# Two-layer transformer kernel: second layer's gate, low-rank and value projections in one matrix product of 168 columns

### Which function is being tuned?

```python
def _L1_attn_ref(x, Wq, Wk, Wv, Wo):
    q = (x @ Wq.T).reshape(B, T, H, Dh)
    k = (x @ Wk.T).reshape(B, T, H, Dh)
    v = (x @ Wv.T).reshape(B, T, H, Dh)
    ...
    scores = jnp.einsum('bhqd,bhkd->bhqk', q, k) * scale
    scores = jnp.where(causal[None, None], -jnp.inf, scores)
    attn = jax.nn.softmax(scores, axis=-1).astype(v.dtype)
    out = jnp.einsum('bhqk,bhkd->bhqd', attn, v)
    return out @ Wo.T

def _L1_ffn_ref(hidden_states, gate_W, gate_b, wi_W, wi_b, wo_W, wo_b, lora_A, lora_B):
    x = hidden_states
    logits = jnp.einsum('bsd,ed->bse', x, gate_W) + gate_b
    top1 = jnp.argmax(jax.nn.softmax(logits, axis=-1), axis=-1)
    base = jnp.einsum('bsd,fd->bsf', x, wi_W) + wi_b
    for i in range(lora_A.shape[0]):
        lora = jnp.einsum('bsr,fr->bsf', jnp.einsum('bsd,rd->bsr', x, lora_A[i]), lora_B[i])
        inter = jax.nn.relu(base + lora)
        expert_out = jnp.einsum('bsf,df->bsd', inter, wo_W) + wo_b
        out = out + (top1 == i)[..., None] * expert_out
    return out

x = L0_attn_x
xn = _layernorm(x); x = x + layer 0 attention(xn) + layer 0 feed-forward(xn)
xn = _layernorm(x); x = x + _L1_attn_ref(xn, ...) + _L1_ffn_ref(xn, ...)
```

### What does the change do?

The weights of gate (8 columns), low rank (32) and values (128) lie side by side, and one product per tile of 128 positions gives all 168 columns, in step 4. Three tiles fill X (504 of 512 columns), and the fourth lies in G[0]. VectorE copies the values to V in step 6, ahead of the last stages of the gate, where it copied them in step 11; what reads tiles out of PSUM there has two instructions, one per bank. G[0] is in use until then, so that hidden piece 1 is begun in step 5 and hidden piece 0 in step 8 (before: 0 in step 5, 1 in step 6); the transposes of the low-rank part move from step 8 to 9, and the pair of hidden pieces is ended in step 10 where it was in step 9. No general work is left in step 6. V has four buffers, as it is now written earlier.

```diff
--- before.py
+++ after.py
@@ -45,9 +45,10 @@
     ("fc1", D), ("w1", HID), ("w2", HID), ("fc2", D),
     ("down", HID), ("lora_b", HID),
 ]
+GA = E1 + E1 * RANK
+
 PARAMS1 = [
-    ("wq", D), ("wk", D), ("wv", D), ("wo", D),
-    ("ga", E1 + E1 * RANK), ("gate_b", NT * E1), ("wi", HID), ("wi_b", NC), ("wof", HID),
+    ("wq", D), ("wk", D), ("wo", D), ("ga_wv", GA + D), ("gate_b", NT * E1), ("wi", HID), ("wi_b", NC), ("wof", HID),
     ("wo_b", S),
 ]
 
@@ -722,7 +723,7 @@
         masks = {n: sb(n, [P, 2, P], BF16) for n in ("mask_qk", "mask_qk_swap", "mask_kq", "mask_kq_swap")}
         ident_swap = sb("ident_swap", [P, P], BF16)
         Q, K = sb("Q", [P, 3, NH // 2, S], BF16), sb("K", [P, 3, NH // 2, S], BF16)
-        V = sb("V", [P, 3, NT, NH, VW])
+        V = sb("V", [P, 4, NT, NH, VW])
         E = sb("E", [P, 2, 5120])
         xn, xnT = sb("xn", [P, NT, D]), sb("xnT", [P, S])
         rope = sb("rope", [P, 2, 2, S])
@@ -747,8 +748,8 @@
         G = [GB[:, 0, :], GB[:, 1, :]]
 
         set_ok, dset_ok, rstd_ok, xn_ok = sem("set_ok"), sem("dset_ok"), sem("rstd_ok"), sem("xn_ok")
-        xT_ps, xT_ok, q_ps, k_ps, rope_ok, v_ps, v_ok = (sem("xT_ps"), sem("xT_ok"), sem("q_ps"), sem("k_ps"),
-                                                         sem("rope_ok"), sem("v_ps"), sem("v_ok"))
+        xT_ps, xT_ok, q_ps, k_ps, rope_ok, v_ok = (sem("xT_ps"), sem("xT_ok"), sem("q_ps"), sem("k_ps"),
+                                                         sem("rope_ok"), sem("v_ok"))
         raw_ok, swap_in = sem("raw_ok"), [sem("q_swap_in"), sem("k_swap_in")]
         ga_ps, low_ps, lowT_ok, hid_ps, hid_ok, ffn_ps, ffn_ok = (sem("ga_ps"), sem("low_ps"), sem("lowT_ok"), sem("hid_ps"),
                                                                   sem("hid_ok"), sem("ffn_ps"), sem("ffn_ok"))
@@ -798,7 +799,7 @@
         SPLIT_AT = {4: (0, 0), 5: (0, 1), 6: (0, 2), 7: (0, 3), 8: (1, 0), 9: (1, 1), 10: (1, 2), 11: (1, 3)}
 
 
-        BEGUN_AT, HIDDEN_AT = {5: 0, 6: 1, 11: 2, 13: 3}, {9: (0, 1), 14: (2, 3)}
+        BEGUN_AT, HIDDEN_AT = {5: 1, 8: 0, 11: 2, 13: 3}, {10: (0, 1), 14: (2, 3)}
         FFN = [(i, c) for i in range(NT) for c in range(NC)]
         FFN_AT = {15: FFN[0:4], 16: FFN[4:5], 18: FFN[5:9], 19: FFN[9:13], 0: FFN[13:16]}
 
@@ -850,6 +851,14 @@
                 return u, 2, UN - SHIFT + k, 1, on[4]
             j, n = divmod(k - SHIFT, UN)
             return (t, j - 1, n, j % 2, on[3]) if j else (u, 3, n, 0, on[4])
+
+
+        GV = GA + D
+
+        def gate_values(lo, width):
+
+            return [(slice(0, NT - 1), X[:, 0:(NT - 1) * GV].rearrange("p (t c) -> p t c", c=GV)[:, :, lo:lo + width]),
+                    (slice(NT - 1, NT), G[0][:, 0:GV].rearrange("p (t c) -> p t c", c=GV)[:, :, lo:lo + width])]
 
         def value_quad_of(j, t, u, on):
             return [(u, 2, on[4]), (u, 3, on[4]), (t, 0, on[3]), (t, 1, on[3])][j]
@@ -1175,7 +1184,7 @@
 
                             store_parts(act, s.back(2), 1)
                             load_stack(act, s.back(2), 1)
-                    if k == 8 and on[1]:
+                    if k == 9 and on[1]:
                         act.wait_ge(low_ps, a.i + 1)
                         nc.scalar.activation(lowT[:, :], X[:, :], ACT.Copy).then_inc(lowT_ok, 1)
                     for c in HIDDEN_AT.get(k, ()) if on[1] else ():
@@ -1275,7 +1284,7 @@
                 w = S - kb * P
                 for h in range(4):
                     c = ECOL[(h, kb)]
-                    mm = pe.matmul(AVB[32 * h:32 * h + VW, kb * P:S], V[:, t.par, kb, 4 * q + h, :], E[:, buf, c:c + w],
+                    mm = pe.matmul(AVB[32 * h:32 * h + VW, kb * P:S], V[:, t.i % 4, kb, 4 * q + h, :], E[:, buf, c:c + w],
                                    start=(kb == 0), stop=(kb == NT - 1))
                 if kb == NT - 1:
                     mm.then_inc(av_ps, 1)
@@ -1304,25 +1313,25 @@
                         pe.wait_ge(ffn_ok, a.i)
                     if on[3]:
                         pe.wait_ge(mT_ok, t.i + 1)
+                    pe.wait_ge(raw_ok, 2 * a.i + 1)
                     for i in range(NT):
-                        mm = pe.matmul(X[:, i * 40:(i + 1) * 40], xnT[:, i * P:(i + 1) * P], prm("ga"),
-                                       start=True, stop=True)
+                        bank, lo = (X, i * GV) if i < NT - 1 else (G[0], 0)
+                        mm = pe.matmul(bank[:, lo:lo + GV], xnT[:, i * P:(i + 1) * P], prm("ga_wv"), start=True, stop=True)
                     mm.then_inc(ga_ps, 1)
-                if k == 8 and on[1]:
+                if k == 9 and on[1]:
                     pe.wait_ge(top_chain.sem, top_chain.steps * (a.i + 1))
+                    pe.wait_ge(v_ok, a.i + 1)
                     for i in range(NT):
                         mm = pe.transpose(X[:, i * P:(i + 1) * P], low[:, i, :], identf)
                     mm.then_inc(low_ps, 1)
-                if k == 10 and on[1]:
-                    pe.wait_ge(lowT_ok, a.i + 1)
-                    for i in range(NT):
-                        mm = pe.matmul(X[:, i * P:(i + 1) * P], xnT[:, i * P:(i + 1) * P], prm("wv"),
-                                       start=True, stop=True)
-                    mm.then_inc(v_ps, 1)
                 if k in BEGUN_AT and on[1]:
                     c = BEGUN_AT[k]
-                    if c < 2:
-                        pe.wait_ge(raw_ok, 2 * a.i + c + 1)
+                    if c == 0:
+
+                        pe.wait_ge(top_chain.sem, top_chain.steps * (a.i + 1))
+                        pe.wait_ge(v_ok, a.i + 1)
+                    elif c == 1:
+                        pe.wait_ge(raw_ok, 2 * a.i + 2)
                     else:
                         pe.wait_ge(hid_ok, NC * a.i + c - 1)
                     pe.matmul(G[c % 2][:, :], prm("wi")[:, c * P:(c + 1) * P], xnT[:, :], start=True, stop=False)
@@ -1372,7 +1381,7 @@
                     if i == 0:
                         pe.wait_ge(hid_ok, NC * seq.i + c + 1)
                     if i == c == 0:
-                        pe.wait_ge(v_ok, seq.i + 1)
+                        pe.wait_ge(lowT_ok, seq.i + 1)
                     mm = pe.matmul(X[:, i * P:(i + 1) * P], hid[:, c, i * P:(i + 1) * P],
                                    prm("wof")[:, c * D:(c + 1) * D], start=(c == 0), stop=(c == NC - 1))
                     if i == NT - 1 and c == NC - 1:
@@ -1512,14 +1521,16 @@
 
                 ch, tt = top_chain, nc.vector.tensor_tensor
 
-                te = lambda k: X[:, 256 + 128 * k:256 + 128 * k + NT * E1].rearrange("p (t e) -> p t e", e=E1)
+                te = lambda k: G[0][:, 256 + 128 * k:256 + 128 * k + NT * E1].rearrange("p (t e) -> p t e", e=E1)
                 chosen = picked[:, :].rearrange("p (t e) -> p t e", e=E1)
                 per_t = best[:, :].unsqueeze(2).to_broadcast([P, NT, E1])
-                ga = X[:, 0:NT * 40].rearrange("p (t c) -> p t c", c=40)
                 if stage == 0:
                     ch.begin(dve, a)
                     dve.wait_ge(ga_ps, a.i + 1)
-                    ch.step(tt(te(0), ga[:, :, 0:E1], prm("gate_b").rearrange("p (t e) -> p t e", e=E1), ALU.add))
+                    for tiles, logits in gate_values(0, E1):
+                        last = tt(te(0)[:, tiles, :], logits, prm("gate_b").rearrange("p (t e) -> p t e", e=E1)[:, tiles, :],
+                                  ALU.add)
+                    ch.step(last)
                     ch.step(nc.vector.tensor_reduce(best[:, :], te(0), AX.X, ALU.max))
                     ch.step(tt(te(1), te(0), per_t, ALU.is_equal))
                 if stage == 1:
@@ -1532,9 +1543,11 @@
                     if past(a.i):
                         dve.wait_ge(low_ps, a.i)
                     for lo in (0, 2 * LR):
-                        last = tt(low[:, :, lo:lo + LR].rearrange("p t (e r) -> p t e r", r=RANK),
-                                  ga[:, :, E1:40].rearrange("p t (e r) -> p t e r", r=RANK),
-                                  chosen.unsqueeze(3).to_broadcast([P, NT, E1, RANK]), ALU.mult)
+                        for tiles, ranks in gate_values(E1, LR):
+                            n = tiles.stop - tiles.start
+                            last = tt(low[:, tiles, lo:lo + LR].rearrange("p t (e r) -> p t e r", r=RANK),
+                                      ranks.rearrange("p t (e r) -> p t e r", r=RANK),
+                                      chosen[:, tiles, :].unsqueeze(3).to_broadcast([P, n, E1, RANK]), ALU.mult)
                     ch.last(last)
                     ch.end()
 
@@ -1553,15 +1566,14 @@
                     if k == 5 and on[1]:
                         top1(a, 0)
                     if k == 6 and on[1]:
+                        if past(4 * (a.i - 3)):
+                            dve.wait_ge(av_ps, 4 * (a.i - 3))
+                        for tiles, values in gate_values(GA, D):
+                            last = nc.vector.tensor_copy(V[:, a.i % 4, tiles, :, 0:DH],
```

(13 more changed lines are left out.)

### What did one profiled run look like?

How to read it: one execution, slowest core, us unless ns; L and a number is a source line. 1 busy time by engine, 2 the same in 40 slices (tenths; PEclk the granted TensorE clock), 3 DMA queues, 4 the chain that set the end, 5 groups by cost and what they waited for, 6 DMA issues and landing times.

```text
span 1205.1 us, 25277 instructions
## 1 busy us (share of the span) xinstructions
PE 1088.8 (90%) x10154; PEld 661.6 (55%) x10170; DVE 777.4 (65%) x1605; ACT 593.2 (49%) x821; POOL 504.1 (42%) x488
## 2 busy tenths in 40 slices
PE   7999999999996737899999999999999999999773
PEld 3667667667666414455455455555555555555341
DVE  4787787787773427676766676677676677666430
ACT  2453443443440201366656656655665665565572
POOL 2453453453442724633643643642652652651000
PEclk9999999999999758799999999999999999999897
DMA  5000000000000234225435434435435434534122
GB/s 187 18 10 10 19 10 10 18 10 10 1 2 3 65 51 85 67 73 116 111 95 125 114 96 119 116 91 121 119 93 114 120 94 112 123 97 98 57 67 72
DMA packets 83326, 87.89 MB, mean 73 GB/s; under 512 B 11545, under 2 KB 65834, under 8 KB 83082
## 3 DMA queue, kind: packets, MB, share of 16 engines
q1 hardware_dynamic: 62714, 55.38, 20.5%
q10 hardware_dynamic: 20496, 30.89, 8.2%
HBM read 42.66 MB, written 34.41 MB: 64 GB/s over the span
## 4 chain that ended last, share of the span: by engine, by line
PE 46%; DMA 8%; DVE 5%; POOL 3%; ACT 2%; issue 2%; ACTq 1%; SPq 0%; POOLq 0%
PE l_AVB L1278 11%; PE l_MB L1214 8%; PE l_TB L1261 4%; PE l_GB L1328 4%; PE l_X L1376 4%; DMA head_rows<-l_avs 4%; PE l_MB L1232 3%; PE l_TB L1232 3%; DVE l_negmax L1462 2%; DMA l_K<-qk_parts 1%; PE l_GB L1299 1%; PE l_GB L1301 1%; DMA qk_parts<-l_parts 1%; DVE l_negmax L1464 1%; PE l_X L1319 1%
## 5 line engine op out<-in xcount | busy, mean ns | idle before, releaser
L1089 ACT ACTIVATE l_E<-l_TB 128x1024 f32<-128x1024 f32 x297 | 304.3, 1024 | 239.6 <-PE l_TB L1232 239.6
L1462 DVE TENSOR_REDUCE l_negmax<-l_MB 128x2 f32<-128x1024 f32 x124 | 151.6, 1223 | 124.4 <-PE l_MB L1232 123.9
L1214 PE MATMUL l_MB<-l_K,l_Q 48*128 48x512 bf16 x992 | 124.0, 308 | 56.1 <-DMA l_K<-qk_parts 30.4
L1464 DVE TENSOR_REDUCE l_negmax<-l_MB 128x2 f32<-128x768 f32 x124 | 118.7, 957 | 83.7 <-PE l_MB L1232 83.7
L1278 PE MATMUL l_AVB<-l_E,l_V 128*16 128x512 f32 (+3 forms) x2048 | 153.4, 441 | 1.8 <-ACT l_E L1089 1.8
L1214 PEld LDWEIGHTS l_MB<-l_K,l_Q 48*128 48x128 bf16 x992 | 33.9, 94 | 182.4 <-issue 59.1
L990 POOL TENSOR_SCALAR l_mparts<-l_negmax 128x64 bf16<-128x64 f32 x15 | 5.8, 390 | 278.4 <-DVE l_negmax L1467 278.4
L1261 PE MATMUL l_TB<-l_Q,l_K 51*128 51x256 bf16 (+3 forms) x950 | 114.4, 297 | 2.8 <-ACT l_E L1089 2.8
L1467 DVE TENSOR_REDUCE l_negmax<-l_MB 128x4 f32<-128x1024 f32 x62 | 75.8, 1223 | 42.1 <-PE l_MB L1232 42.1
L1278 PEld LDWEIGHTS l_AVB<-l_E,l_V 128*16 128x16 f32 x2048 | 53.8, 97 | 88.4 <-issue 68.9
L1232 PE MATMUL l_MB<-l_mask_qk,l_identb 64*128 64x128 bf16 x620 | 94.7, 230 | 0.0
(11 more groups left out here) (190 smaller groups left out, 2308.4 us busy)
## 6 DMA issues: line engine op xcount, KB each, us to landing
head_rows<-l_avs ACTq DMA_DIRECT2D x64, 256.0 KB, 2.7
l_Q<-qk_parts SPq DMA_DIRECT2D x192, 64.0 KB
qk_parts<-l_parts SPq DMA_DIRECT2D x31, 384.0 KB, 3.0
l_K<-qk_parts SPq DMA_DIRECT2D x180, 64.0 KB
l_rope<-l_rope SPq DMA_DIRECT2D x64, 128.0 KB, 2.1
resid<-x SPq DMA_DIRECT2D x16, 256.0 KB, 2.8
l_heads<-head_rows ACTq DMA_DIRECT2D x16, 256.0 KB, 4.1
l_normed<-recip_rows ACTq DMA_DIRECT2D x16, 256.0 KB, 3.3
```

The lines of the kernel that those rows point to most:

```text
L1089: nc.scalar.activation(E[:, buf, 1024 * n:1024 * n + 1024], banks[:, :, :].rearrange("p b c -> p (b c)"), ACT.Exp, scale=SCALE).then_inc(e ...
L1214: pe.matmul(banks[:, h % 2, lo:lo + w], Q[rows, m.par, g, qt * P:w], K[rows, m.par, g, 0:w], start=i < 2, stop=False, skip_group_check=True)
L1462: last = red(negmax[:, m.par, 3, h:h + 2], banks[:, :, :], AX.X, ALU.max, negate=True)
L1464: red(negmax[:, m.par, 2, h:h + 2], banks[:, :, 0:384], AX.X, ALU.max, negate=True)
```

### How long did it take before?

| | before |
|---|---|
| median of 3 executions | 1202.41 us (1195.63 to 1208.16) |
| profiled execution | 1206.9 us, span 1205.1 us |
| TensorE (PE) busy | 1088.8 us, 90% of the span |
| VectorE (DVE) busy | 777.4 us, 65% |
| ScalarE (ACT) busy | 593.2 us, 49% |
| GpSimd (POOL) busy | 504.1 us, 42% |

### Faster or slower?

Slower: a run takes 1.9% more time than it did.

| | before | after |
|---|---|---|
| median | 1201.81 us (1195.63 to 1208.16) | 1223.55 us (1215.69 to 1231.96) |
| ratio | | 1.0188, 95% interval 1.0137 to 1.0239 |
| span of the profiled execution | 1205.1 us | 1230.2 us |
| TensorE busy | 1088.8 us | 1084.1 us |
| VectorE busy | 777.4 us | 780.3 us |

The change made the kernel 1.9% slower. In the profiled executions TensorE is busy for 4.7 us less and the span is 25.1 us longer. Most of that, 21.5 us, is lost in the 12 full turns, 1.8 us in each. The profiled execution of the kernel after (1231.96 us) is the slowest of its four, so that what comes and goes weighs more in it than in the median.

The account below looks back on a forecast made before the run. TensorE was taken to bound the second layer's steady turns; -0.75 + 0.9 + 0.2 + 0.25 = +0.6 us a turn, 7 us over some 12 turns, less perhaps 2 us, gave 1207 us, 8 times in 10 between 1195 and 1218.

Parts of the forecast that it names:

- a sum of +0.6 us a turn: Second layer's full turns: -0.75 of TensorE work, +0.9, +0.2 and +0.25 us of waits; 7 us over some 12 turns.
- four tiles of 168 columns: Step 4, TensorE: the joined group should take 1.2 to 1.45 us, likeliest 1.36, shrinking TensorE's work by 0.75 us a turn.
- the hole in step 6: Step 6: no general work left, so TensorE stands about 0.9 us while VectorE's chain needs 1.8 us.
- the wider copy of V and low-rank products: VectorE before step 7's reduction: about 0.75 us each, mostly hidden by 2.28 us of value products; 0.2 us is left.
- the wait behind the transposes: TensorE's wait of 0.43 us moves from step 8 to 9 and stays.
- ScalarE's two hidden pieces, copy and exponential in a row: Steps 10 and 11: this row of work on ScalarE delays the scores of step 12 by about 0.25 us.
- the filling turns: Turns where TensorE waits anyway: they give perhaps 2 us of the loss back.
- The strongest way to the faster side: Cheap two-piece reads, ScalarE keeping pace, a 1.2 us group, step 6 partly refilled: 0.5 us a turn gained, 1195 us.

### Why the prediction had the way right and the size wrong

The kernel was forecast at 1207 us, between 1195 and 1218, from a sum of +0.6 us a turn. It took 1223.55 us, and in the profiled executions a turn took 1.8 us more than before. The cause is twofold. Work taken out of TensorE in the middle of the turn earned nothing there, while a wider group in a full step (+0.27 us) and ScalarE's longer row of work ahead of the scores of step 12 (+0.53 us) cost 0.80 us a turn, 9.5 us of the 21.5 us lost in the 12 turns. And a wait of ScalarE for a DMA in step 14, which the forecast never priced, grew and pulled TensorE's clock down with it: 0.98 us a turn in steps 15 to 17, 11.8 us of them.

- That four tiles of 168 columns take about 1.36 us: right, 1.33 us, where the two groups they replace took 2.10 us. TensorE's busy time fell by 0.55 us in a turn at full clock (43.30 to 42.75 us) and by 4.7 us in all.
- That the hole in step 6 gives back 0.9 us: right. TensorE has 0.9 us of scores in this step and it lasts 1.95 us, the maxima, VectorE's reduction of 1.22 us and the hand-over. Put more plainly than the forecast did: in this kernel an ordinary step is not shorter than 1.93 to 1.97 us (1.80 us behind the value products), however little TensorE has in it. With a product of 1.05 us put back into step 6 it took 1.95 us again; with three of four value tiles taken out of step 10 of the kernel before, 0.82 us of work, that step went from 1.97 to 1.95 us, the turn stayed at 44.16 us, and the kernel at a ratio of 0.9987 (0.9946 to 1.0027). Work moved from step 10 into step 4, which was full, made step 4 longer (1.95 to 2.22 us) and no other step shorter by more than 0.02 us. The Trainium skill, "Perfetto Trace Analysis", Identifying the Most-Contended Engine, warns that the busy share of matmuls is not a good measure of how close a kernel is to roofline, because pipelined instructions look smaller in a trace. The trace here shows another weakness of that share: PE was 90% busy, and 0.82 us of its work in a turn could go without any gain.
- That the wider copy of V and low-rank products cost 0.2 us in step 7: too high; the reduction ended at 777.94 and the next maxima started at 778.05, right behind the value products, so it was hidden, and step 7 took 3.00 us where it took 2.99 us.
- That the wait behind the transposes moves with them: right; step 9 took 1.95 us, as long as a full step, and step 8 stayed at 1.80 us.
- That ScalarE's two hidden pieces, copy and exponential in a row delay the scores of step 12 by 0.25 us: right in kind, half in size. With the second hidden piece put behind the exponential and the load moved away, the turn fell from 44.24 to 43.72 us, so it is 0.52 us. With the same piece moved and the load left where it was, the kernel took 1232.04 us, and nothing was gained: steps 15 to 17 took back what step 12 gave.
- Steps 4 to 12 together were forecast at +0.6 us and measured at +0.80 us (0.78 us with the load moved away in both kernels), a small miss. That the filling turns give 2 us back was wrong: they took 130.3 us before and 130.4 us after.
- The step that failed is one that the forecast left out: it ended the account of a turn at step 12. In step 14 ScalarE issues, ahead of the last two hidden pieces, a load that waits for the head store of step 11. In the kernel before, this store took 7.0 us on average to land, and the load was issued 0.88 us behind the next store, where 0.4 to 0.5 us is the least; in seven turns of 12 it came later than that. So the wait was there already, and the sum put its growth at nothing. After the change landings took 7.7 us, with 0.22 us less time between the two stores, and the load came 1.33 us behind, up to 2.92 us. TensorE's waits for the hidden pieces went from 5.2 to 11.2 us over the 12 turns, in the turn shown with 1.25 us in one piece, and the granted clock then fell from 1.00 to 0.50 (from 2.4 to 1.2 GHz) for about 3 us. One turn of 12 had this before and lasted 46.86 us; four had it after and lasted 47.8 to 50.0 us. With the load moved behind the hidden pieces, alone, the changed kernel took 1203.66 us, no turn had a fallen clock, and its ratio went from 1.0188 to 0.9988.
- How much of the loss is which: in the 12 profiled turns 9.5 us are steps 4 to 12, and 11.8 us are steps 15 to 17, the wait and the clock. The executions leave the share open. By medians, the late load in both kernels leaves 1203.66 - 1189.74 = 13.9 us of the 21.7 us (measured on two chips). By ratios to the kernel before on the same chip it leaves 0.9988 / 0.9825 = 1.017 of 1.019, so that the move was worth nearly as much in the kernel before as after; but the 0.9825 has an interval of 0.9744 to 0.9906, too wide to tell. That the wait and the clock cost time in both kernels is shown. That they cost more after the change rests on the profiles: with the load in step 14, steps 15 to 17 took 8.4 us in a turn of the kernel before and 8.9 us with its value tiles left out, against 9.4 us in the changed kernel, 9.5 us with step 6 filled again and 10.1 us with the second hidden piece moved.
- The strongest way to the faster side that was named, a cheap group that fills what ran late (1195 us), did not come: the group was as cheap as hoped, and there was no late work to fill step 6.

Why the store takes so long to land is seen only in part. The stores of steps 6 and 19 land in 2.0 to 5.1 us. That of step 11 falls among the 12 loads of the Q stack (issued at 768.12 to 772.27 in the turn shown of before, the store at 771.20) and a store of 384 KB by SyncE (774.07). The 96 full turns of the eight profiles differ in how many of the 12 loads were issued ahead of the store: with five to seven it landed in 3.6 to 5.2 us (four turns), with eight in 4.0 to 8.0 us (eight turns), with nine or more in 5.2 to 9.7 us (84 turns). In ten of 12 turns of before it was nine, and in ten of 12 after the change, which issues the store 1.0 us later in the turn, all 12. The Trainium skill, "DMA: Bandwidth & Descriptors", Queues, rings and completion order, says that the semaphore increment of a DMA lands only after every earlier write from the same DMA engine, across its queues; by that a store behind many other transfers is late, and the counts agree with it in direction. No run took the neighbours away, so this is argued, not shown.

On the clock the Trainium skill, "TensorE: Matmul & The Clock Gate", HAM oscillation, describes matmul bursts between DMA waits that restart at half clock each time. The trace agrees in kind: waits in step 15 and then a granted clock of 0.50, and none of it with the load moved. In the turn shown the clock was still 1.00 when the matmuls resumed, at 747.92, and fell about 2 us later.

### What carries over to other kernels?

In a pipeline of fixed steps, write down the floor of a step (here about 1.95 us, maxima, reduction and hand-over) and price a change as max(work, floor) step by step: work taken from a step at its floor earns nothing, and work put into a full one costs nearly in whole (0.32 us more in step 4 made it 0.27 us longer). Then follow every in-order queue to the end of the turn: a wait for a DMA on ScalarE that costs little in most turns today can cost more when the schedule in front of it shifts by half a us, and moving the waiting load behind the compute that TensorE needs was worth 1.7% on the kernel before (ratio 0.9825, 0.9744 to 0.9906), about as much as the change that was studied lost.

### What did the runs show of the hardware?

- One idle stretch of TensorE of 1.25 us, in 2 us with busy shares of 0.67 and 0.08, was followed by a granted clock of 0.50 for about 3 us; eight matmuls that take 1.09 us at 2.4 GHz took 1.90 us there. Of two turns with nearly equal waits in front, the one with such a fall took 2.3 us more (48.24 against 45.9 us).
- A DMA store of 256 KB landed in 2.0 us when little else was moving (step 6 of the turn shown of before, DMA share 0.04 in the us in which it was issued) and in up to 9.7 us behind nine or more loads of 64 KB.
- The kernel before scattered from 1195.6 to 1220.2 us over all its executions, and with the load in step 15 four executions lay between 1188.9 and 1192.4 us. The changed kernel with the same move still scattered from 1201.2 to 1214.1 us in ten, so that this wait need not be all of it.
